# Top-k attention and routed FFN: the threshold is picked on VectorE, its check moves behind one selection of the next group, and the exponentials are spread over five gaps

**Profile.** The page is one execution under the profiler, slowest core; times in us unless marked ns, Lnnn a source line. Parts: engine busy times, 40 slices in busy tenths (PEclk is TensorE's granted clock), DMA queues, the critical chain, the costliest instruction groups (busy, mean ns, idle before and its releaser), DMA issues. The chain is left out here.

```text
span 1473.0 us, 21854 instructions
## 1 busy us (share of the span) xinstructions
PE 955.4 (65%) x5768; PEld 572.0 (39%) x5768; DVE 1122.7 (76%) x2975; ACT 1121.0 (76%) x1676; POOL 908.5 (62%) x2394
## 2 busy tenths in 40 slices
PE   5842366777666666676666776646666666446898
PEld 4620233333333333333333333323333333324676
DVE  3657788888888888888888888799888888627132
ACT  2348889898888888888998888858989898562221
POOL 3016877777777777777777777768777777433100
PEclk9955556555555555555555555556565555556999
DMA  5621111111111111111111111101111111200000
GB/s 142 222 72 15 15 16 16 16 16 16 16 16 16 16 16 16 15 16 16 16 16 16 16 16 16 16 8 16 16 16 16 15 16 16 52 16 8 6 5 11
DMA packets 74138, 37.42 MB, mean 25 GB/s; under 512 B 44660, under 2 KB 67320, under 8 KB 73992
## 3 DMA queue, kind: packets, MB, share of 16 engines
q1 hardware_dynamic: 73992, 35.84, 13.2%
HBM read 27.95 MB, written 7.87 MB: 24 GB/s over the span
## 5 line engine op out<-in xcount | busy, mean ns | idle before, releaser
L702 ACT ACTIVATE signs<-arena,trial 128x1601 int8<-128x1601 f32 x512 | 829.4, 1627 | 118.9 <-POOL trial L558 72.1
L931 PE MATMUL ps<-qst,kst 74*128 74x256 bf16 (+1 forms) x832 | 329.6, 400 | 236.1 <-DVE drop L1502 141.6
L934 PE MATMUL ps<-ident_b,drop 128*128 128x128 bf16 (+1 forms) x1664 | 333.7, 303 | 0.0
L1285 DVE MAX8 cand<-y 128x8 f32<-128x200 f32 (+1 forms) x1024 | 287.5, 355 | 9.9 <-issue 0.4
L713 ACT ACTIVATE arena<-ps 128x512 f32<-128x512 f32 (+1 forms) x448 | 225.9, 558 | 89.2 <-PE ps L934 89.1
L1471 DVE TENSOR_SCALAR_CACHE_REDUCE arena<-ps,shift 128x1601 f32<-128x1601 f32 x128 | 240.2, 1877 | 64.1 <-PE ps L978 63.8
L949 PE MATMUL ps<-arena,V_all 128*9 128x256 f32 (+1 forms) x1664 | 214.0, 606 | 79.8 <-ACT arena L713 58.3
L934 PEld LDWEIGHTS ps<-ident_b,drop 128*128 128x128 bf16 (+1 forms) x1664 | 237.9, 143 | 47.8
L1279 DVE SCALAR_TENSOR_TENSOR y<-arena,trial 128x1601 f32<-128x1601 f32 x128 | 245.7, 1919 | 7.7 <-ACT signs L702 7.5
L978 PE MATMUL ps<-kst,qst 72*128 72x512 bf16 (+1 forms) x512 | 188.7, 520 | 94.7 <-DVE arena L1471 66.8
L931 PEld LDWEIGHTS ps<-qst,kst 74*128 74x128 bf16 (+1 forms) x832 | 120.2, 144 | 280.7 <-issue 128.8
(11 more groups left out here) (192 smaller groups left out, 1271.3 us busy)
## 6 DMA issues: line engine op xcount, KB each, us to landing
kst<-k_parts SPq DMA_DIRECT2D x192, 75.0 KB
k_parts<-arena SPq DMA_DIRECT2D x12, 400.2 KB, 4.2
arena<-in_ctxT SPq DMA_DIRECT2D x4, 800.5 KB
arena<-in_ctx SPq DMA_DIRECT2D x4, 768.0 KB
qst<-q_parts SPq DMA_DIRECT2D x192, 12.0 KB
q_parts<-arena SPq DMA_DIRECT2D x36, 64.0 KB, 1.6
qst<-tops SPq DMA_DIRECT2D x128, 0.5 KB
V_all<-in_W SPq DMA_DIRECT2D x1, 1536.0 KB
```

The costliest lines, as they stand in the source:

```text
L702: act.activation(signs[:, k, :], S_at(g, k), ACT.Sign, bias=trial[:, col(t)], scale=-1.0, accum_out=sgn[r % 2][:, col(t)]).then_inc(s_cnt[ ...
L931: pe.matmul(ps_x(x)[0:m, q:q + L], kst[0:3 * PART + 2, n % HR, c * P:c * P + m], qst[0:3 * PART + 2, n % HR, :], start=True, stop=False)
L934: mm = pe.matmul(ps_x(x)[0:m, q + t * P:q + t * P + P], drop[h * QT + t][:, c * P:c * P + m], ident_b[:], start=False, stop=(t == QT - 1))
L1285: dve.max(cand[:, k, 8 * i:8 * i + 8], y[k % 2][:, i * SEG:e])
```

**Timings so far.**

| | before |
|---|---|
| median of three executions | 1477.3 us (1473.74 to 1478.76) |
| profiled execution, its own time | 1474.76 us |
| span of the profile | 1473.0 us |
| busy: VectorE / ScalarE / TensorE / GpSimd | 76% / 76% / 65% / 62% |
| ScalarE Sign with sum (L702), x512 | 829.4 us busy, 1627 ns each |
| VectorE 8-highest of 200 columns (L1285), x1024 | 287.5 us busy, 355 ns each |
| GpSimd's sum tree in `settle` (L604), x96 | 65.6 us busy |
| VectorE replace on 64 columns (L1300), mean from 700 to 1000 us | 211 ns |
| granted TensorE clock, mean | 0.607 of full speed |

**Computes.**

```python
# x (4, 256, 128), ctx (4, 1601, 128), 16 heads of 8
Q, K, V = heads(layernorm(x) @ Wq.T + bq), heads(ctx @ Wk.T + bk), heads(ctx @ Wv.T + bv)
scores = einsum('bhqd,bhkd->bhqk', Q, K) / sqrt(8)
topk_scores, topk_idx = top_k(scores, 800)          # half of the 1601 keys of every row
attn = zeros_like(scores).at[..., topk_idx].set(softmax(topk_scores))
x = x + einsum('bhqk,bhkd->bhqd', attn, V) @ Wo.T + bo
# then, on layernorm(x): one of 8 experts per token, gelu, a projection, a layer norm, a residual
```

**Patch.** The selection among the ordered values moves from GpSimd's `settle` to the end of VectorE's `order`: for each of the four tiles two fused compare-multiply instructions over 23 columns with a running sum, eight in all, write the threshold and the next value. What is left on GpSimd is `judge`. The total of the marks is made by four more one-column matmuls in `marks`, not by a reduce in `verify`. On VectorE, `verify` and the first two masks move ahead of the second selection, and the first eviction with them. On TensorE, `scores(s, 3)` stands ahead of `values_of(s-3, 0)`. On ScalarE the first six exponentials of a step are made in three pairs, not two threes. GpSimd's `highest` goes behind the third trial, and SyncE's loads of the next group ahead of its `highest`.

```diff
--- before.py
+++ after.py
@@ -93,16 +93,13 @@
         cand = sb("cand", [P, G, NSEG * 8])
         top = sb("top", [P, G, NV])
         hit = sb("hit", [P, G, NV - 1])
-        pick = sb("pick", [P, 2 * G, NV - 1])
-        sums = sb("sums", [P, 2 * G])
-        thr4, nxt = sums[:, 0:G], sums[:, G:2 * G]
-        found = sb("found", [P, G])
+        pick = sb("pick", [P, G, NV - 1])
+        nxt = sb("nxt", [P, G])
+        found, early, full, tied = (sb(n, [P, G]) for n in ("found", "early", "full", "tied"))
         c_one4 = sb("c_one4", [P, G])
         rank = sb("rank", [P, G])
         seg8 = sb("seg8", [P, G])
         bad = sb("bad", [P, G])
-        bad2 = sb("bad2", [P, G])
-        badf = sb("badf", [1, 1])
         badi = sb("badi", [1, G + 1], I32)
         mx = sb("mx", [P, 2, G])
 
@@ -331,7 +328,7 @@
             return ps[:, 4 + x % XB, :]
 
         def ps_bad(g):
-            return ps_x(g * 2 * XN)[0:1, 0:G]
+            return ps_x(g * 2 * XN)[0:1, 0:G + 1]
 
         CHAIN = [0, 1, 2, 6]
         UP = [0, 0, 4, 0]
@@ -470,12 +467,12 @@
 
             for s in range(NG + 4):
                 on = stages(s)
-                if on[1]:
-                    highest(s - 1)
                 if on[5]:
                     stacked(2 * s + 2)
                     stacked(2 * s + 3)
-                else:
+                if on[1]:
+                    highest(s - 1)
+                if not on[5]:
                     epilogue_loads(s)
 
             for b in range(B):
@@ -585,47 +582,24 @@
                     pool.tensor_scalar(trial[:, col(t)], f_u[:, col(j)], gain[:, col(j)], goal[:, col(h * QT + j)],
                                        ALU.mult, ALU.add).then_inc(s_thr[3], 1)
 
-            def settle(g):
-
-                n = NV - 1
+            def judge(g):
+
                 pool.wait_ge(s_top, g + 1)
-                pool.tensor_tensor(hit[:], ranks[:].unsqueeze(1).broadcast_to([P, G, n]),
-                                   rank[:].unsqueeze(2).broadcast_to([P, G, n]), ALU.subtract)
-                pool.tensor_tensor(bad2[:], top[:, :, 1], trial[:, col(g * G, G)], ALU.subtract)
-                pool.drain()
-                pool.tensor_scalar(hit[:], hit[:], 0.0, None, ALU.is_equal)
-                pool.tensor_scalar(bad2[:], bad2[:], 0.0, None, ALU.is_lt)
-                pool.drain()
-                pool.tensor_tensor(pick[:, 0:G, :], hit[:], top[:, :, 0:n], ALU.mult)
-                pool.tensor_tensor(pick[:, G:2 * G, :], hit[:], top[:, :, 1:n + 1], ALU.mult)
-                pool.drain()
-                while n > 3:
-                    m = (n + 1) // 2
-                    pool.tensor_tensor(pick[:, :, 0:n - m], pick[:, :, 0:n - m], pick[:, :, m:n], ALU.add)
-                    pool.drain()
-                    n = m
-                pool.tensor_tensor(pick[:, :, 0], pick[:, :, 0], pick[:, :, 1], ALU.add)
-                pool.drain()
-                pool.tensor_tensor(sums[:], pick[:, :, 0], pick[:, :, 2], ALU.add)
-                pool.drain()
-
-
-                pool.tensor_tensor(bad[:], seg8[:], thr4, ALU.subtract)
-                pool.tensor_scalar(found[:], thr4, 0.0, None, ALU.is_gt)
-                pool.tensor_tensor(thr[:, col(g * G, G)], thr4, c_one4[:], ALU.mult)
-                pool.tensor_tensor(nxt, nxt, thr4, ALU.subtract)
-                pool.drain()
-                pool.tensor_scalar(bad[:], bad[:], 0.0, None, ALU.is_lt)
-                pool.tensor_scalar(nxt, nxt, 0.0, None, ALU.is_equal)
-                pool.drain()
-                pool.tensor_tensor(bad[:], bad[:], bad2[:], ALU.mult)
-                pool.drain()
-                pool.tensor_tensor(bad[:], bad[:], found[:], ALU.mult)
-                pool.drain()
-
-                pool.tensor_scalar(bad[:], bad[:], -LOST, LOST, ALU.mult, ALU.add)
-                pool.drain()
-                pool.tensor_tensor(bad[:], bad[:], nxt, ALU.add).then_inc(s_badr, 1)
+                t4 = thr[:, col(g * G, G)]
+                pool.tensor_tensor(early[:], top[:, :, 1], trial[:, col(g * G, G)], ALU.subtract)
+                pool.tensor_tensor(full[:], seg8[:], t4, ALU.subtract)
+                pool.tensor_tensor(tied[:], nxt[:], t4, ALU.subtract)
+                pool.tensor_scalar(found[:], t4, 0.0, None, ALU.is_gt)
+                pool.drain()
+                pool.tensor_scalar(early[:], early[:], 0.0, None, ALU.is_lt)
+                pool.tensor_scalar(full[:], full[:], 0.0, -LOST, ALU.is_lt, ALU.mult)
+                pool.tensor_scalar(tied[:], tied[:], 0.0, LOST, ALU.is_equal, ALU.add)
+                pool.drain()
+                pool.tensor_tensor(early[:], early[:], found[:], ALU.mult)
+                pool.drain()
+                pool.tensor_tensor(early[:], early[:], full[:], ALU.mult)
+                pool.drain()
+                pool.tensor_tensor(bad[:], early[:], tied[:], ALU.add).then_inc(s_badr, 1)
 
 
             pool.wait_ge(s_st0, B)
@@ -636,6 +610,11 @@
                     first_step(s - 1, 0)
                     first_step(s - 1, 1)
                     after_first(s - 1)
+                    second_step(s - 1, 0)
+                    second_step(s - 1, 1)
+                    after_second(s - 1)
+                    third_step(s - 1, 0)
+                    third_step(s - 1, 1)
                     highest(s - 1)
                 if s == NG:
                     pool.wait_ge(s_ex, 16 * B)
@@ -643,14 +622,8 @@
                         pool.tensor_tensor(xb[h].rearrange("p (n d) -> p n d", n=QT),
                                            xb[h].rearrange("p (n d) -> p n d", n=QT),
                                            bob[:].unsqueeze(1).broadcast_to([P, QT, D]), ALU.add).then_inc(s_exb, 1)
-                if on[1]:
-                    second_step(s - 1, 0)
-                    second_step(s - 1, 1)
-                    after_second(s - 1)
-                    third_step(s - 1, 0)
-                    third_step(s - 1, 1)
                 if on[2]:
-                    settle(s - 2)
+                    judge(s - 2)
                 if s == NG:
                     pool.wait_ge(s_epk, 16)
                     pool.tensor_copy(picks_b, picks).then_inc(s_epb, 1)
@@ -787,10 +760,11 @@
                 counts(1, 0)
                 if on[4]:
                     heads_out(s - 4, 1)
+                exps(0, 2)
                 counts(1, 1)
-                exps(0, 3)
+                exps(2, 4)
                 counts(2, 0)
-                exps(3, 6)
+                exps(4, 6)
                 if s >= NG:
                     early_parts(s, 0)
                 counts(2, 1)
@@ -964,7 +938,10 @@
                 pe.wait_ge(s_badr, g + 1)
                 if g >= 1:
                     pe.wait_ge(s_exp, g * 2 * XN - XB + 1)
-                pe.matmul(ps_bad(g), ones[:], bad[:], start=True, stop=True).then_inc(s_badc, 1)
+                pe.matmul(ps_bad(g)[:, 0:G], ones[:], bad[:], start=True, stop=True)
+                for k in range(G):
+                    mm = pe.matmul(ps_bad(g)[:, G:G + 1], ones[:], bad[:, k:k + 1], start=(k == 0), stop=(k == G - 1))
+                mm.then_inc(s_badc, 1)
 
             def scores(s, k):
                 t = s * G + k
@@ -1105,10 +1082,10 @@
                 exps(6, 9)
                 if s >= NG:
                     early_parts(s, 1)
+                if on[0]:
+                    scores(s, 3)
                 if on[3]:
                     values_of(s - 3, 0)
-                if on[0]:
-                    scores(s, 3)
                 exps(9, 12)
                 if on[3]:
                     add_parts(s - 3, 0)
@@ -1301,6 +1278,12 @@
                         if i == 0:
                             dve.tensor_scalar(rank[:], rank[:], 2.0 ** 23, -2.0 ** 23, ALU.add, ALU.add)
                         dve.drain()
+                dve.drain()
+                for k in range(G):
+                    dve.scalar_tensor_tensor(hit[:, k, :], ranks[:], rank[:, k:k + 1], top[:, k, 0:NV - 1],
+                                             ALU.is_equal, ALU.mult, accum_out=thr[:, col(g * G + k)])
+                    dve.scalar_tensor_tensor(pick[:, k, :], ranks[:], rank[:, k:k + 1], top[:, k, 1:NV],
+                                             ALU.is_equal, ALU.mult, accum_out=nxt[:, k:k + 1])
                 dve.drain().then_inc(s_top, 1)
 
             def bisect(g, k):
@@ -1477,10 +1460,7 @@
 
             def verify(g):
                 dve.wait_ge(s_badc, g + 1)
-                dve.tensor_copy(badi[:, 0:G], ps_bad(g))
-                dve.tensor_reduce(badf[:], ps_bad(g), AX.X, ALU.add)
-                dve.drain()
-                dve.tensor_copy(badi[:, G:G + 1], badf[:])
+                dve.tensor_copy(badi[:], ps_bad(g))
                 dve.drain()
                 rows = dve.value_load(badi[0:1, G:G + 1], min_val=0, max_val=G * MOST)
                 with dve.If(rows > 0):
@@ -1507,14 +1487,15 @@
                 if on[2]:
```

(5 more changed lines are left out.)

**Effect.** New time over old: 1.0437, so slower.

The changed kernel takes 1539.85 us (median of four, 1539.11 to 1542.02) against 1475.52 us of before (four, 1473.01 to 1478.76): the ratio is 1.0437, with a 95% interval of 1.0411 to 1.0463. It is slower by 64 us.

What follows compares the result with a forecast made beforehand. A loop between VectorE and ScalarE, through the other engines, was taken to bound the step: 40.7 us, 3.1 us more than before, times 29 steps gives 90 us more, thus 1567 us, expected between 1532 and 1590 us.

Steps and rivals of the forecast that it cites:

- The loop: Across the engines, from marks through check, evictions, exponentials and back to marks: sets the step, 40.7 us after the change.
- first part: From VectorE's check to the end of the third eviction: grows from 19.3 us to about 23.2 us.
- The oversized term: From third eviction to next check: 18.3 us becomes about 17.5 us, gaining about 1 us, with marks costing 0.2 us.
- Steps and edges: Whole kernel: 3.1 us more in each of 29 steps with scores and masks, 90 us in all.
- A step whose reasoning left something out: VectorE's second selection and candidates, 4.2 us, move between check and third eviction, adding to a loop of 19.3 and 18.3 us.
- The way to the other side: If marks never make VectorE wait, its work alone sets a 35.9 us step, 1428 us; faster by over 0.3%: chance 0.13.
- The sums on VectorE: Eight sums moved to VectorE, at most some 0.2 us each, lie in its new idle time.

**Why the prediction was right in direction and mechanism, and 27 us too high.**

- **The main cause is VectorE's new order, made worse by TensorE's.** The change put the check and the first masks ahead of the second selection, so that selection and its candidates (4.1 us) came to lie between the check and the third eviction. With that undone alone, the kernel took 1425.0 us, not 1539.9 us: it costs 115 us, and all the rest of the change gains 50 us on the 1475.5 us of before.
- **The loop.** The forecast was that the step is set by a loop: marks, check, masks, evictions, TensorE's last scores and values, exponentials, counts, the second half's values, marks. Its first part, from the check to the end of the third eviction, was forecast at 23.2 us and measured 23.0 us on average (23.0 us too with TensorE's order undone, 18.9 us with VectorE's order undone; 19.2 us before). VectorE was to come early to the check and wait: 144.5 us in all, 54.0 us before.
- **The oversized term.** The forecast sum was 40.7 us a step, 3.1 us more than 37.56 us; the steady steps are 39.6 us, 2.05 us more. It is the second part, from the third eviction to the next check, that was mis-sized: forecast at 17.5 us, it measured 16.6 us on average. In the 19 steady steps it takes three lengths, and they go with TensorE's granted clock in it. It is 15.6 to 15.9 us in eight steps (clock 0.77 or 0.78 of full speed), 16.9 to 17.1 us in nine (0.70) and 18.3 us in two, where the clock stays at the lower of its two levels throughout (0.50). The forecast was summed with the durations of before (3.58 us for the 26 values matmuls, 1.51 us for the scores), which are those of the lower level; at the upper one the scores took 0.85 us. It also counted 1 us as gained by scores that start right after the eviction. Little of that gain shows: at the lower level the second part takes 18.3 us, as it did before at 0.55. So the forecast left out the clock and counted a gain of which little shows. It came within 1 us of the average since the two errors have opposite signs. That part is luck.

  The windows view, over the second part of three steps (length, busy us of TensorE, its loads, VectorE, ScalarE, GpSimd, then granted clock, share and GB/s of the DMA):

```profile
740.69:756.57 15.88, 12.13 (x105) 6.04 (x105) 11.33 (x62) 13.01 (x21) 7.24 (x23) 0.77 0.08 18
700.58:717.64 17.06, 13.15 (x105) 6.77 (x105) 11.33 (x61) 13.42 (x22) 6.92 (x23) 0.70 0.09 18
659.27:677.55 18.28, 16.27 (x105) 8.26 (x105) 11.31 (x60) 13.65 (x22) 7.24 (x23) 0.50 0.07 16
```

  The same 105 matmuls keep TensorE busy 12.1 to 16.3 us, and VectorE's work is the same in all three.
- **Steps and edges.** The forecast multiplied 3.1 us by 29 steps, 90 us in all, and left the edges out. By the checks in both traces, the first comes 6 us earlier, the next 29 steps take 74 us more (1099 to 1173 us; of that the first two have 8 us and the three from the one repair on 13 us), the long one near the end takes 6 us less (71.0 to 64.6), and what is left 3 us more: 65 us of span. So of the 27 us between forecast and result, 16 us lie in the steps and 9 us in the edges; the remaining 2 us are that the forecast counted from 1477.3 us, where the time before beside the result is 1475.5 us.
- **A step whose reasoning left something out.** The forecast took 19.3 and 18.3 us of before as the two parts of a loop, and the moved selection as an addition to the first. Two stretches that follow each other always sum to the step, whether a loop runs through them or not. In the trace of before, the values (at 708.33 us, after a wait of 2.08 us) were released by ScalarE's exponentials and not by the third eviction, so the loop did not close there; in the changed order of TensorE it does, since the scores wait for the eviction (2.20 us, to 740.76) and the values stand behind them. With the values ahead of the scores again, these 3.5 us run while the eviction is awaited, and the kernel took 1477.7 us; with only VectorE's order moved, on the kernel before, it took 1486.8 us at an unchanged step of 37.54 us (first part 4.1 us longer, second part 4.1 us shorter). The sum used the right order, so its number holds, but it did not say that the loss needs both changes: VectorE's order costs 48 us with the old order on TensorE and 115 us with the new one, and TensorE's new order without it changes only 5 us, to the good.
- **The way to the other side** was VectorE's own work: 35.9 us a step and 1428 us, if the marks never made it wait. With VectorE's order undone the kernel shows it: 35.7 us, of which VectorE waits 0.5 us at the check, and 1425.0 us. The step was well sized; that the time agrees so closely is in part luck, as the 29 steps gave 40 us (forecast 49 us) and the edges, which were left out, 9 us. In the changed kernel the condition failed, since the marks are released by ScalarE's last exponentials and their values, which the check cannot overtake.
- **The sums on VectorE** were put at 0.2 us each at most. They follow each other every 0.16 us, 1.3 us for eight, and lie within VectorE's waits. The sums, the marks and the short GpSimd check gave nothing in a usual step by themselves: with the old orders, ScalarE's old threes and the earlier `highest`, the step stayed at 37.5 us.

The trace shows the way of reading that the Trainium skill gives in "Perfetto Trace Analysis", section "Optimization Strategy": find the gaps of an engine and the semaphore that ends them. The busy shares alone (VectorE 76% and 75%, ScalarE 76% and 73%) would not have told a gain from a loss; the gap of 4.5 us at the check did.

**What to carry to other kernels.**

When work is moved in an engine's list, find the loop through the other engines that passes the place, and ask whether the work now lies between the wait that opens the stretch and the last thing that another engine waits for. A check that depends on another engine should come as late as its engine can bear: moved ahead it turns into a wait, and everything behind it becomes late. Before a sum of stretches is called a loop, look at every wait in it and see that the link before is what ended it. Test two changes of order one by one and together; here their costs do not add (48 us for VectorE's, -5 us for TensorE's, 110 us for both).

**What the runs showed of the hardware.**

**TensorE's clock rose though its waits grew.** The windows view, from 240 to 480 and from 480 to 720 us, before and after:

```profile
240.00:480.00 240.00, 165.88 (x993) 94.17 (x994) 207.39 (x525) 214.35 (x320) 177.34 (x474) 0.54 0.12 15
480.00:720.00 240.00, 167.13 (x1005) 93.82 (x1003) 204.10 (x544) 212.94 (x320) 177.98 (x480) 0.54 0.12 16
```

```profile
240.00:480.00 240.00, 142.32 (x984) 82.02 (x984) 197.63 (x582) 202.58 (x302) 146.36 (x378) 0.59 0.10 15
480.00:720.00 240.00, 142.49 (x984) 82.25 (x984) 198.66 (x584) 202.88 (x303) 146.91 (x379) 0.59 0.10 15
```

A step shows eight more one-column matmuls after, and otherwise the same work on TensorE. Its busy time falls from 166 to 142 us in 240 us, which is from 26.0 to 23.5 us a step, and the mean clock rises from 0.54 to 0.59: the clock sits at 1.2 GHz for most of a step and at 2.4 GHz in a stretch of it. In the changed kernel the weights matmuls that start at 706.65 us and the ones behind them show both levels, after TensorE had run scores, values and weights without a gap since 700.64 us:

```profile
706.65 0.41 PE L908 MATMUL ps<-ident_b,drop 128*128 128x128 bf16 x2
...
707.01 0.28 PE L908 MATMUL ps<-ident_b,drop 128*128 128x128 bf16 x2
...
709.88 0.85 PE L955 MATMUL ps<-kst,qst 72*128 72x512 bf16 x4
```

The Trainium skill, "TensorE: Matmul & The Clock Gate", section "What's actually happening", has the clock at one of two levels, the upper one after sustained work. The trace agrees for that stretch (0.85 us for the scores against 1.52 us at 700.64). It does not show why two of the 19 steps stay at the lower level with the same work.

Which change of order raises the clock depends on the other. Over the whole run the granted clock is 0.607 of full speed before and 0.655 with that order alone on the kernel before; in the changed kernel with both orders undone it is 0.616, and with only TensorE's undone 0.647. With TensorE's new order it goes the other way: 0.636 with VectorE's order undone, 0.627 in the changed kernel. In the changed kernel the upper level pays part of the waits back: with the lower level in every second part the steps would be 41.4 us, an estimate from the two steps that are so, and not 39.6 us on average. Why one order of work is granted more than another was not tested.

**Short GpSimd instructions stretch to the end of a VectorE selection.** The timeline after, on GpSimd and VectorE:

```profile
734.71 1.88 DVE L1256 SCALAR_TENSOR_TENSOR y<-arena,trial 128x1601 f32<-128x1601 f32 x1
...
735.16 1.49 POOL L519 TENSOR_TENSOR w_off<-f_at,i_off 128x4 f32<-128x4 f32 x1
```

The GpSimd instruction has four columns and takes 0.20 us elsewhere (at 744.35 us in the kernel before); here it ends at 736.65 us, with the selection, which ends at 736.59 us. The selection reads two SBUF inputs. The Trainium skill, "SBUF — State Buffer", section "SBUF: two separate sides", says that GpSimd and a VectorE instruction with two SBUF inputs contend for a port pair that one of them holds for its whole instruction; the trace agrees.

ScalarE's trials pass through GpSimd, so where VectorE's long instructions lie matters for ScalarE too. With VectorE's new order alone on the kernel before, the first half's second trial falls beside two masks and a selection:

```profile
736.17 2.00 DVE L1502 TENSOR_SCALAR drop<-arena,thr 128x1601 bf16<-128x1601 f32 x2
...
736.32 1.89 POOL L554 TENSOR_SCALAR gain<-gain 128x2 f32<-128x2 f32 x1 [0.16 <-issue]
...
738.09 1.88 DVE L1279 SCALAR_TENSOR_TENSOR y<-arena,trial 128x1601 f32<-128x1601 f32 x1
...
738.39 2.11 POOL L558 TENSOR_SCALAR trial<-f_u,gain,trial 128x1 f32<-128x1 f32 x2 [0.18 <-issue]
...
740.21 1.63 ACT L702 ACTIVATE signs<-arena,trial 128x1601 int8<-128x1601 f32 x1 [3.21 <-POOL trial L558]
```

In the kernel before, the same GpSimd instructions take 0.26 us (at 736.76) and 0.66 us (at 737.19), and ScalarE waits 1.66 us, not 3.21 us, at that place. How much of the times comes from this was not measured.
